# Graph attention layer with residual layernorm: counting by signs, per-tile merge flags in columns, and two long stages joined in one program

**Profile.** The page is one execution under the profiler, slowest core; times in us unless marked ns, Lnnn a source line. Parts: engine busy times, 40 slices in busy tenths (PEclk is TensorE's granted clock), DMA queues, the critical chain, the costliest instruction groups (busy, mean ns, idle before and its releaser), DMA issues. The chain is left out here.

```text
span 2612.0 us, 58442 instructions
## 1 busy us (share of the span) xinstructions
PE 1852.8 (71%) x14649; PEld 1494.7 (57%) x14650; DVE 1625.4 (62%) x4834; ACT 1620.2 (62%) x3682; POOL 1773.1 (68%) x1799
## 2 busy tenths in 40 slices
PE   4657777677776677776178777788888888887315
PEld 4645555555555555555156666566776766766314
DVE  6534544444455444554068778788788787887756
ACT  8976677766777767775145656656656666565304
POOL 2006777777777777777677777777777777777355
PEclk9998888888888888888566777877777777776555
DMA  4022333323333223331144444444444444446303
GB/s 190 0 67 86 90 100 96 92 88 88 99 94 96 88 88 97 93 99 42 41 108 110 108 109 110 109 108 110 109 110 109 110 110 108 110 109 95 71 18 96
DMA packets 161592, 245.56 MB, mean 94 GB/s; under 512 B 44655, under 2 KB 104989, under 8 KB 161275
## 3 DMA queue, kind: packets, MB, share of 16 engines
q0 software_dynamic: 70528, 133.75, 20.5%
q1 hardware_dynamic: 84502, 107.97, 13.7%
q10 hardware_dynamic: 6509, 3.20, 0.4%
HBM read 216.08 MB, written 28.70 MB: 94 GB/s over the span
## 5 line engine op out<-in xcount | busy, mean ns | idle before, releaser
L1078 POOL DMA_INDIRECT attend_kv<-kv_rows,attend_rec x880 | 860.5, 978 | 281.2 <-issue 267.7
L682 POOL DMA_INDIRECT sorted_records<-rank_record,rank_row x832 | 803.6, 966 | 314.8 <-issue 247.8
L1139 PE MATMUL attend_sum_ps<-attend_wv,attend_hot 128*128 128x136 f32 x1760 | 370.7, 392 | 75.9 <-ACT attend_piece L1245 50.9
L1107 PE MATMUL attend_q_ps<-q,attend_hot_t 128*128 x2640 | 348.4, 249 | 80.1 <-DVE attend_prod L1294 70.1
L1139 PEld LDWEIGHTS attend_sum_ps<-attend_wv,attend_hot 128*128 128x128 f32 x1760 | 341.9, 287 | 91.2 <-issue 90.9
L870 DVE TENSOR_TENSOR rank_before<-rank_same_ps,below 128x512 bf16<-128x512 f32 x208 | 134.0, 686 | 372.9 <-PE rank_same_ps L728 372.9
L1107 PEld LDWEIGHTS attend_q_ps<-q,attend_hot_t 128*128 128x128 bf16 x2640 | 251.1, 100 | 170.8 <-issue 101.7
L1294 DVE TENSOR_TENSOR attend_prod<-attend_q_ps,attend_kv 128x512 f32<-128x512 f32 x220 | 142.2, 688 | 231.6 <-DMA attend_kv<-kv_rows,attend_rec 231.6
L1222 ACT CAST attend_hot<-attend_hot_b 128x1024 f32<-128x1024 bf16 x110 | 221.8, 2016 | 95.2 <-DVE attend_hot_b L1351 76.1
L771 PE MATMUL rank_project_ps<-w_kvq,rank_x_t 128*128 128x256 f32 x100 | 61.0, 714 | 289.5 <-ACT rank_x_t L826 289.5
L800 ACT ACTIVATE rank_off<-iota_r,neg_lo 128x128 bf16<-128x128 bf16 x832 | 254.8, 394 | 13.9 <-DVE rank_record L947 13.8
(11 more groups left out here) (273 smaller groups left out, 4204.1 us busy)
## 6 DMA issues: line engine op xcount, KB each, us to landing
rank_edges<-in_edge_attr SPq DMA_DIRECT2D x103, 512.0 KB
rank_lo_rows<-lo_by_tile SPq DMA_DIRECT2D x104, 256.0 KB, 3.6
attend_kv<-kv_rows,attend_rec POOLq DMA_INDIRECT x880
sorted_records<-rank_record,rank_row POOLq DMA_INDIRECT x832, 2.1
sorted_records<-prepare_blank POOLq DMA_DIRECT2D x8, 888.0 KB, 11.1
attend_rec<-sorted_records SPq DMA_DIRECT2D x110, 64.0 KB
merge_rows<-prepare_zero POOLq DMA_DIRECT2D x2, 1800.0 KB, 23.3
kv_rows<-rank_kv_out SPq DMA_DIRECT2D x49, 64.0 KB
```

Of the source, the lines that this page charges most:

```text
L682: pool.indirect_dma_start(rec_dram[:, :], bass.IndirectOffsetOnAxis(ap=row[:, v, t:t + 1], axis=0), record[:, v, t, :], None).then_inc(sca ...
L1078: pool.indirect_dma_start(kv[:, v, t, :], None, kv_dram[:, :], bass.IndirectOffsetOnAxis(ap=rec[:, v, t, H + 2:H + 3], axis=0)).then_inc(k ...
L1107: mm = pe.matmul(q_ps[:, q, t, :], hot_t[:, u, 4 * q + t, :], q3[:, ds(bucket[4 * q + t], 1), part, :], start=(part == 0), stop=(part == 2))
L1139: mm = pe.matmul(sum_ps[:, bank, i * W:(i + 1) * W], hot[:, u, t, :], wv[:, v % 4, t, :], start=True, stop=True)
```

**Starting point.**

| what | value |
|---|---|
| median of three runs | 2615.47 us (2612.23 to 2616.1) |
| the profiled execution, its time and its span | 2613.68 us, 2612.0 us |
| busy PE, DVE, ACT, POOL | 1852.8, 1625.4, 1620.2, 1773.1 us |
| `prepare`: first one-hot on DVE, first POOL work of `tables` | 22.0 us, about 156 us |
| `rank`: first scatter, last scatter | 194.4 us, about 1275 us |
| `attend`: first gather, last gather | about 1285 us, about 2416 us |
| `merge`: first DVE instruction, first scatter | 2452.5 us, 2531.6 us |
| the two scans of `merge` over 1760 elements (L1543, L1544) | 5.04 us and 4.97 us |
| `finish`: first load, end of the span | 2542.5 us, 2612.0 us |
| granted TensorE clock, 0:130, 200:700, 1800:2300 us | 1.00, 0.84, 0.74 of full speed |

**Computes.**

```python
q = (x @ q_w.T + q_b).reshape(n, HEADS, HEAD_DIM)
k = (x @ k_w.T + k_b).reshape(n, HEADS, HEAD_DIM)
v = (x @ v_w.T + v_b).reshape(n, HEADS, HEAD_DIM)
row, col = (edge_index[0], edge_index[1])
scores = einsum('ehd,ehd->eh', q[row], k[col]) / sqrt(HEAD_DIM)
scores = scores + edge_emb @ eb_w.T + eb_b
seg_max = segment_max(scores, row, num_segments=n)
exp_scores = exp(scores - seg_max[row])
seg_sum = segment_sum(exp_scores, row, num_segments=n)
attn = exp_scores / (seg_sum[row] + 1e-10)
out = segment_sum(attn[..., None] * v[col], row, num_segments=n).reshape(n, HIDDEN)
y = layernorm(x + out @ out_w.T + out_b)
```

**Modification.**

- Constants: fewer operations split `src` into `hi` and `lo`; the weight loads go out from ACT's queue, the second constants block is folded into the first, and the zeroing of `acc` moves from `constants` to `prepare`, in eighths.
- Counting (`prepare`): DVE still makes one-hots for nine steps of thirteen. For the other four ACT makes, in place of a square and then `Relu`, one `Sign` of (row + 0.5 - lo); these products go to a sum of their own, and one matmul with a difference matrix turns it back into counts.
- The table of starting slots is made at the head of ranking, with DVE making the first four steps' row one-hots in place of ACT; the tile-to-bucket table is made after ranking's last step.
- `rank` and `attend` are one block. Each engine goes from one to the other after `handover` reaches 3, one each from SP (its stores are done), POOL (its scatters are done) and DVE (the bucket table).
- `attend`'s last steps put sums and adds in another order.
- `merge`: most flags per tile are computed in columns (128 x 7) after PE has turned the segment ends, in place of rows (8 x 880). Adding the two halves of `acc` moves from POOL to DVE, in pieces between the other work. `x_rows` isn't cleared; rows that were blank hold other rows of `x`. Scatters wait per tile.
- `finish`: the output bias, as three bf16 parts in one matrix, is added by a matmul into the projection's PSUM instead of to `x_rows` on POOL.
- Ranking's pause in POOL's scatters, on `slots_ready, s + 3`, reads the same before and after.

```diff
@@ build @@
+            with nc.Block() as block:
+                @block.sync
+                def _(sp):
+                    ranking[0](sp)
+                    attending[0](sp)
...
@@ prepare @@
-    R = 8
-    ours = [v for v in range(R) if v not in (1, 4, 6)]
-    theirs = [1, 4, 6]
+    R = 13
+    theirs = [2, 5, 8, 11]
+    ours = [v for v in range(R) if v not in theirs]
...
+                    for t in range(G):
+                        mm = pe.matmul(up_ps[:, 0:BC], up_to[:, i, t, :], hot_hi[:, v, :, t], start=False, stop=False)
...
+            pe.matmul(step_ps[:, 0:BC], step_of[:], up_sum[:], start=True, stop=True).then_inc(stepped, 1)
...
-                for t in range(G):
-                    ins = act.activation(off2[:, i, t, :], c["iota_r"][:], ACT.Square,
-                                         bias=r["neg_lo"][:, ds((R * k + v) * G + t, 1)])
...
-                act.activation(hot_of[:, i], off2[:, i], ACT.Relu, bias=1.0, scale=-1.0).then_inc(hot_of_ready, 1)
...
+                for t in range(G):
+                    at = (R * k + theirs[i]) * G + t
+                    ins = act.activation(up_to[:, i, t, :], r["iota_h"][:], ACT.Sign, bias=r["neg_lo"][:, at:at + 1])
+                ins.then_inc(up_ready, 1)
...
+                half = acc[:, k // 4, quarter * (k % 4):min(B, quarter * (k % 4 + 1)), :].rearrange("p b w -> p (b w)")
+                act.activation(half, c["ones"][:, 0:1].broadcast_to([P, half.shape[1]]), ACT.Identity, scale=0.0)
@@ rank @@
+        next_hi(0, 0)
+        early_lo(0)
+        table()
+        next_hi(0, 1)
+        early_lo(1)
+        early_lo_t(0)
+        early_lo_t(1)
         in_fours(dve, step, SI, 8)
...
+        tile_buckets()
...
+            dve.tensor_tensor(hot_lo[:, s % 2], bcast(c["iota_r"][:], 1, G), bcast(r["lo"][:, s * G:(s + 1) * G], 2, P),
+                              ALU.is_equal).then_inc(lo_ready, 1)
@@ attend @@
+        pool.wait_ge(handover, 3)
             in_fours(pool, step, ST)
@@ merge @@
-            pool.memset(x_rows[:], 0.0).then_inc(x_cleared, 1)
-            with pool.Fori(0, B // FB) as i:
-                half = lambda m: acc[:, m, ds(i * FB, FB), :]
-                pool.tensor_tensor(half(0), half(0), half(1), ALU.add)
-
-            pool.wait_ge(x_in, 48)
-            with pool.Fori(0, B // FB) as i:
-                residual = x_rows[:, ds(i * FB, FB), :]
-                pool.tensor_tensor(residual, residual, bcast(c["b_rows"][:, 3 * D:], 1, FB), ALU.add)
-            pool.wait_ge(total_kept, MT)
...
+                pool.wait_ge(total_kept, j + 1)
...
-            then(dve.tensor_tensor(last_row[:], whole[:], carry[:, 1:T + 1], ALU.mult))
-            then(dve.tensor_scalar(last_row[:], last_row[:], -1.0, 1.0, ALU.mult, ALU.add))
-            then(dve.tensor_tensor(last_row[:], last_row[:], carry[:, 0:T], ALU.mult))
...
+            dve.tensor_tensor(carry[:], here, end_b, ALU.is_equal)
+            dve.tensor_tensor(flag[:, 0], here, end, ALU.is_equal)
+            dve.tensor_tensor(flag[:, 1], here_n, end, ALU.is_equal)
...
+            for i in range(6, 9):
+                dve.tensor_tensor(half(0, i), half(0, i), half(1, i), ALU.add)
@@ finish @@
+                pe.matmul(out_ps[:, 0:4, :], onesb[:], bcast(bias3[:], 1, 4), start=True, stop=False)
+                pe.matmul(out_ps[:, 4:FB, :], onesb[:], bcast(bias3[:], 1, FB - 4), start=True, stop=False)
```

More of the change, by code:

```diff
@@ L89, in build @@
         acc = sb("acc", [P, 2, B, W], F32)
-        with ExitStack() as queries:
+        with ExitStack() as signals, ExitStack() as queries:
+            handover = signals.enter_context(nc.semaphore("handover"))
             q3 = queries.enter_context(nc.sbuf_tensor("q3", [P, B, 3, D], BF16))
@@ L97, in build, with _ @@
                     "neg_lo": rsb("neg_lo", [P, CI], F32),
-                    "start_a": rsb("start_a", [P, BC], BF16), "start_r": rsb("start_r", [P, BC], BF16),
+                    "iota_h": rsb("iota_h", [P, P], BF16), "cnt": rsb("cnt", [P, BC], F32),
                 }
[L100 to L105, removed]
+                constants(nc, c, r, src, dst, q_w, q_b, k_w, k_b, v_w, v_b, out_w, out_b, eb_w, eb_b)
+                prepare(nc, c, r, acc, rec_dram, merge_dram, lo_dram)
+                ranking = rank(nc, signals, ranks, handover, c, r, q3, edge, x, kv_dram, rec_dram, lo_dram)
+            attending = attend(nc, signals, queries, handover, c, q3, acc, kv_dram, rec_dram, piece_dram, ends_dram)
+            with nc.Block() as block:
[3 more added lines that the diff above has]
+                    attending[0](sp)
+                @block.gpsimd
+                def _(pool):
+                    ranking[1](pool)
+                    attending[1](pool)
+                @block.tensor
+                def _(pe):
+                    ranking[2](pe)
+                    attending[2](pe)
+                @block.scalar
+                def _(act):
+                    ranking[3](act)
+                    attending[3](act)
+                @block.vector
+                def _(dve):
+                    ranking[4](dve)
+                    attending[4](dve)
         x_rows = sb("x_rows", [P, B, D], F32)
@@ L144, in _ @@
[L144 to L150, removed]
@@ L191, in _ @@
+            pe.matmul(bias_ps[:, 3 * D:], c["ones"][0:1, :], c["b_out"][:], start=True, stop=True).then_inc(bias_spread, 1)
         @block.scalar
         def _(act):
[L193 to L198, removed]
+            for k, w in enumerate((k_w, v_w, q_w, out_w)):
+                act.dma_start(w_raw[:, k, :], w).then_inc(w_in, 16)
@@ L335, in prepare @@
     full, left = CI // P, CI % P
-    assert ROWS == P * per * G and B % 2 == 0 and SI % R == 0 and 0 < left
+    apart = (N - per) // P
+    quarter = -(-B // 4)
+    assert ROWS == P * per * G and B % 2 == 0 and SI % (4 * R) == 0 and SI // R == 8 and 0 < left and (P - 1) * apart + per <= N
     with ExitStack() as ctx:
@@ new lines, in rank @@
+    next_a = sb("next_a", [P, 2, G + 1, BC], BF16)
+    next_r = sb("next_r", [P, 2, G + 1, BC], BF16)
+    bias_t = sb("bias_t", [GH, 2, P], F32)
+    picked = sb("picked", [P, G, BC], F32)
+    slotf = sb("slotf", [P, G], F32)
+    slot = sb("slot", [P, G], I32)
+    within = sb("within", [P, G], I32)
+    tile8 = sb("tile8", [P, G], I32)
+    group = sb("group", [P, G], I32)
+    row = sb("row", [P, 4, G], I32)
+    record = sb("record", [P, 4, G, RW], I32)
+    x_rows = sb("x_rows", [P, 2, D], F32)
@@ new lines, in rank @@
+    x_t = sb("x_t", [P, P], F32)
+    kv_out = sb("kv_out", [P, 2, 2 * D], F32)
+    q_out = sb("q_out", [P, 2, D], F32)
+    q_left = sb("q_left", [P, 2, D], F32)
+    toti = sb("toti", [P, BC], I32)
+    tiles = sb("tiles", [P, B], F32)
+    last_tile = sb("last_tile", [P, B], F32)
+    first = sb("first", [P, BC], F32)
+    ends_at = sb("ends_at", [B, 1], F32)
+    project_ps = psum("project_ps", [P, 512], F32)
+    edge_ps = psum("edge_ps", [P, 2, 4, P], F32)
+    next_ps = psum("next_ps", [P, 512], F32)
@@ new lines, in rank @@
+    picked_ready, slotf_ready, bits_ready, rows_ready, meta_kept = map(
+        sem, ("picked_ready", "slotf_ready", "bits_ready", "rows_ready", "meta_kept"))
+    cleared, totalled, tabled, table_ready, ends_turned, ended_ready, bucket_summed = map(
+        sem, ("cleared", "totalled", "tabled", "table_ready", "ends_turned", "ended_ready", "bucket_summed"))
+    LAST = SI - 1
+    tail = EC - LAST * G
+    assert 0 < tail < G and SI % 4 == 0 and G * BC + GH <= 512
+    in_sixteenths = lambda k, v: 16 * (2 * k + v // 2 + 1) + (16 if last(k, v) else 0)
@@ new lines, in rank, with rank_on_sp, load_lo, load_edges @@
+    EARLY = 4
+    half = T // 2
+    tot_ps, base_ps = slot_ps[:, 0:BC], slot_ps[:, 256:256 + B]
+    ended = edges_t[0:B].rearrange("p u t e -> p (u t e)")[:, 0:T]
+    def rank_on_sp(sp):
+        by_col = edge[0:EC * P, :].rearrange("(p j) d -> p j d", p=P)
+        tile = lambda dram, b: dram[ds(b * BN, BN), :]
+        def load_lo(k, v):
+            s = 4 * k + v
+            if not until(k, v, 4):
+                sp.wait_ge(lo_kept, s - 3)
+                sp.sem_inc(c["carrier"], 1)
+            rows = lo_dram[ds(s * G, G), :].rearrange("(a t) e -> a (t e)", a=1)
+            sp.dma_start(lo_rows[:, v].rearrange("p t e -> p (t e)"), rows.broadcast_to([P, G * P])).then_inc(lo_in[v], 16)
+        def load_edges(k, v):
+            s, u = 4 * k + v, v % 2
+            if not until(k, v, 2):
+                sp.wait_ge(edges_turned, 2 * s - 2)
+                sp.sem_inc(c["carrier"], 1)
+            if last(k, v):
+                sp.dma_start(edges[:, u, 0:tail, :], by_col[:, LAST * G:EC, :]).then_inc(edges_in[u], 16)
+                sp.dma_start(edges[0:REST, u, tail, :], edge[EC * P:E, :]).then_inc(edges_in[u], 16)
+            else:
+                sp.dma_start(edges[:, u, :, :], by_col[:, ds(s * G, G), :]).then_inc(edges_in[u], 16)
+        def load_x(k, v):
```

(218 more changed lines are left out.)

1686 lines of the change are left out of this document (732 added, 954 removed).

**Estimate beforehand.** POOL's indirect DMAs were taken to pace the two long stages, 2180 us unchanged. From the other 435 us, head 53, handover 4, attention's last steps 3 and merge 37 sum to 97 us less: 2518 us, range 2494 to 2545.

**Outcome.** Change in run time: -5.1%.

The changed kernel takes 2481.82 us (median of 8 runs, 2480.39 to 2483.82) where the kernel before takes 2615.79 us (median of 8 runs beside it). The ratio is 0.9491, with a 95% interval of 0.9481 to 0.9502: 134 us less. I had forecast 2518 us with a range of 2494 to 2545, so the direction was right and the size was not.

What follows compares the result with a forecast made beforehand.

Steps and rivals of the forecast that it cites:

- Pace of the long stages: Ranking and attention: POOL's 832 scatters and 880 gathers pace them, together 2180 us, left alone by the change.
- Counting: Counting of edges, paced by ACT: about 97 us in place of 134, 37 us less.
- Ranking's start: Counting's end to first scatter: shorter serial table, one block boundary fewer, DVE's first one-hots; about 11 us less.
- The merge: Merge's first instruction to its first scatter: 42 us in place of 79, 37 us less, two scans' 10 us staying.
- Constants: Constants, in the head: about 5 us less.
- The handover: Last scatter to first gather, 10 us apart, mostly the records' load: 4 us less.
- Rival: Attention: a clock lower by a fifth makes PE the pace of 110 steps, about 2640 us; chance 0.03 for slower.

**Why the prediction was right in direction and wrong in size.**

**The main cause.** Attention and ranking are paced by 1,712 indirect DMAs on POOL, which cost the same before and after (1,664 us busy before, 1,667 after). The 134 us came from the stages around them, except for 6 us of waits among ranking's scatters. Two causes are the largest. The counting of edges was paced by ACT, and making one Sign in place of a square and a Relu is worth 33.9 us: with that alone undone the changed kernel took 2515.69 us in place of 2481.82. The merge before was slowed by POOL working beside DVE: POOL ran two loops there, one adding the two halves of the sums `acc`, the other adding the output bias. The kernel before without these loops (its output then lacks one half of `acc` and the bias) took 25.4 us less, and its merge reached the first scatter 28 us sooner. In the other direction, the changed kernel with the first loop back on POOL took 9.2 us more. The rest, of which only the second and third figures have a run of their own: about 20 us of the merge (48.1 less 28), 10.8 us for DVE making ranking's first one-hots, 6.6 us for the joined block of ranking and attention, 10.3 us for the shorter constants, 9 us for the rest of the counting, and about 12 us more between counting and the last scatter. In that stretch the tables' own block had taken 8.9 us (155.24 to 164.17) before ranking's first DVE operation.

**Pace of the long stages: right for attention.** The prediction took the 2,180 us of scatters and gathers as fixed. First to last gather is 1131.2 us before and 1131.7 after; ranking's scatters come below.

**Counting: right in mechanism, 6 us too small.** The prediction summed ACT's work after the change (78 us of signs and 11.7 us of zeroing) and then added 7 us for imperfect overlap, which is 97 us. The stretch measured 90.1 us, with ACT busy without a gap, and the signs 75.8 and the zeroing 13.0 us. In the kernel before ACT had had no gap in the counting either, so nothing called for the allowance. With Sign undone the time rose by 33.9 us, about what the Relus cost (32.7 us), which shows ACT as the pace rather than the number of buffers. DVE is close behind: its one-hots take 49.3 + 36.0 = 85.3 us now. For them the prediction wrote 72 x 0.62 + 37.2 = 87, which is 82; with the 0.689 us that its rows show it is 87. The total didn't hang on it.

**Ranking's start: the term was too small, and its second half was missing.** The prediction gave 11 us to the table of starting slots, the block boundary and DVE's one-hots before the first scatter; it was 16.4. It gave nothing to the stretch from first to last scatter, which shrank by 6.2 us (1079.3 to 1073.1). The changed kernel with the first row one-hots back on ACT shows both: it took 10.8 us more, its first scatter came 5.3 us later, and its scatters again took 1079.3 us from first to last. So this one move was worth time at the first output, and again in the waits of the steps behind it.

**The merge: the step that failed.** The prediction estimated 42 us from the merge's first instruction to its first scatter, in place of 79, and kept the two scans at 10 us. It said that POOL no longer works beside DVE, and put no price on it. The measured stretch is 30.9 us, and the scans take 3.80 + 3.81 = 7.6 us. The price stood in the trace before: one comparison took 17.44 us beside POOL's adds where its two neighbours took 1.74 and 1.72, and row products took 2.29 us beside POOL's second loop and 1.06 after it. The kernel before without POOL's loops, with the same row operations, brought these to 1.70, 1.06 and scans of 3.81 us. Of the 48.1 us by which the merge shrank, 28 are this contest and 20 the other changes. Of the 11 us missed here, the scans are 2.4; where the other 9 belong the record doesn't say, since the 42 us were not divided further. No single term explains the miss: of the 36 us between the forecast and the measured time, the merge has 11, ranking's start and its scatters 12 (5.4 in one term and 6.2 in one put at nothing), counting 6 and the constants 5. The merge's is the largest error of one term.

The Trainium skill, "SBUF — State Buffer", section "Who interferes with whom", says that a DVE instruction with two SBUF inputs contends with a GpSimd instruction that reads SBUF, and that the one that comes second is blocked until the first is through. The runs agree for most of the slowed operations: the comparisons, products and scans have two such inputs. Two of the kernel before's slowed operations have one tensor input (1.94 and 1.83 us beside POOL's second loop, 0.60 and 0.61 without it), so this sentence doesn't cover all of it. With the adding of the halves of `acc` put back on POOL, the first four DVE operations beside it grew by 1.1 to 1.5 us, at most about one POOL add (1.58 us). The kernel before shows more than one add's worth: its comparison grew by 15.7 us, as much as all ten adds took, so there DVE didn't get in between two of them. Nor do the records show which came second, since the comparison's begins at 2459.42 us and the adds' at 2459.55. That section also says that a GpSimd instruction which only writes SBUF doesn't get in the way of two-input operations, and the two comparisons beside POOL's memset took 1.74 and 1.72 us, about the 1.70 us of the third one with POOL idle.

**Constants and handover: small, and both larger than forecast.** The constants gave 10.3 us for a forecast of 5, which had no row behind it. The split of the source indices into two parts has fewer operations, and the second constants block with its own weight load is gone; no run took these apart. The handover gave 5.7 us where 4 were forecast; with ranking and attention as two blocks again, the gap between last scatter and first gather went from 4.9 back to 10.5 us and the kernel took 6.6 us more. The prediction called the gap mostly the records' load; 5.6 of its 10.5 us were the boundary between the blocks.

**Rival: it didn't come.** The prediction's way to end slower was a lower TensorE clock in attention after a shorter head. The granted clock in attention was 0.72 before (1294 to 2410 us) and 0.73 after (1210 to 2330 us), both between the two levels of 1.2 and 2.4 GHz, and the stretch kept its length. The 2640 us given for it don't come out of its own figures either: 86% busy at a clock lower by a fifth is 0.86 / 0.8 = 1.075 of attention's 1131 us, some 85 us more than 2518, which is about 2603 us and still under the time before.

**What stays open.** No run divides the merge's other 20 us. The trace of the kernel before without POOL's loops, laid beside that of the changed kernel, shows where they lie: from the end of the scans to the product of the pieces 17.95 us became 3.13, from there to the first scatter 14.84 became 11.22, and the comparisons ahead of the scans gave 2.0. How the 14.8 us of the first stretch divide between the flags in columns and PE's earlier turns isn't shown, nor what the scatters' wait per tile gives in the second.

**What to carry to other kernels.**

Before you cost a chain on DVE, compare equal operations along it: where one shape takes 1.06 us in one place and 2.3 or 17 us in another, look at what POOL does over the long ones, since work moved to an idle POOL can cost the chain more than it takes off (ten adds moved from DVE to POOL cost 9 us here). When one engine is busy without a gap and the others wait for it, take the new sum of that engine's work for the stretch, with no allowance on top, as long as no other engine's sum passes it (here 90 us of ACT beside 85 of DVE). Count a gain at the head of a pipelined stage up to the first output, and look for a second part in the waits of the steps behind it (5.3 and 6.3 us here).

**What the runs showed of the hardware.**

- The same ten POOL adds of the halves of `acc` took 15.75 us in one kernel, where one DVE operation stood for 17.44 us, and 27.72 us in another, where DVE's operations beside them grew by up to 1.5 us each. The sharing isn't one fixed ratio. What decides between the two patterns was not tried.
- It goes both ways. In the changed kernel POOL's three small selects beside DVE's one-hots took far longer than the same operation in the constants:

```profile
3.70 0.28 POOL L190 TENSOR_SCALAR_AFFINE_SELECT ident<-ident 128x128 f32<-128x128 f32 x1
...
23.49 32.88 POOL L376 TENSOR_SCALAR_AFFINE_SELECT prepare_step_of<-prepare_step_of 128x128 f32<-128x128 f32 x3 [0.16 <-POOL prepare_step_of L373]
```

With Sign undone, where DVE waited 29.7 us for PE in the counting (3.8 in the changed kernel), the same three selects took 9.27 us. They cost nothing here: POOL was done at 56 us and the matrix was needed at 100.
- One boundary between blocks, between the last scatter and the first gather, cost 5.6 us by the gap and 6.6 us in the kernel's time.
